# Three normalisations applied on ScalarE instead of VectorE, and a clamp for the replacement values

### What is the reference?

```python
def layernorm(x):                       # over the last axis, 128 wide
    return (x - mean(x)) / sqrt(var(x) + 1e-5)

def gnn(x):                             # x (64, 128, 128); adj (128, 128); W1 128x256, W2 256x512, W3 512x128
    a = adj * adj
    h = relu(a @ (x @ W1))
    h = relu(a @ (h @ W2))
    return a @ (h @ W3)

def experts(h):                         # 8192 tokens of 128; 8 experts, capacity 1280, w1 128x512, w2 512x128
    probs = softmax(h @ gate_w + gate_b)
    idx = argmax(probs)
    pos = ...                           # the token's number among those of its expert; dropped from 1280 on
    y = relu(buf[idx, pos] @ w1 + b1) @ w2 + b2     # buf: tokens gathered by expert
    return nan_to_num(y * prob * kept, nan=0.0, posinf=10000.0, neginf=-10000.0)

x = x + gnn(layernorm(x))
out = x + experts(layernorm(x))
```

### What was edited?

The three normalisations become ScalarE's Identity activation with a scale and a bias per partition, xhat = rstd * x + shift. VectorE computes shift = -mean * rstd in one small instruction for four tiles of a group; the slot row holds the shift in the place of the mean. VectorE's calls of the scaling become calls of the shift, or go; ScalarE gets the scalings at places of its own in its list. In the replacement, y_pos and y_neg and their sum become a clamp of y to -10000..10000 and one instruction that takes the larger of the clamp and the smaller of y and 0.

```diff
-ROW_MEAN, ROW_RSTD, ROW_PROB, ROW_TOKEN, ROW = P, P + 1, P + 2, P + 3, P + 4
+ROW_SHIFT, ROW_RSTD, ROW_PROB, ROW_TOKEN, ROW = P, P + 1, P + 2, P + 3, P + 4
...
             def power1(g):

                 pool.wait_ge(ve1_set, g + 1)
+                if g > 0:
+                    pool.wait_ge(xn_set, GB * g)
...
+            def ln1_apply(g):
+
+                if g > 0:
+                    act.wait_ge(a_done, g)
+                act.wait_ge(shift1_set, g + 1)
+                for j in range(GB):
+                    nc.scalar.activation(xn[:, j, :], xin[g % 2][:, j, :], ACT.Identity, bias=shift1[:, j:j + 1],
+                                         scale=rstd1[:, j:j + 1]).then_inc(xn_set, 1)
+
+            def ln2_apply(g):
+                r = row[g % 2]
+                act.wait_ge(shift2_set, g + 1)
+                for j in range(GB):
+                    nc.scalar.activation(xn2[:, j, :], r[:, j, 0:D], ACT.Identity, bias=r[:, j, ROW_SHIFT:ROW_SHIFT + 1],
+                                         scale=r[:, j, ROW_RSTD:ROW_RSTD + 1]).then_inc(xn2_set, 1)
+
+            def norm(n):
+                r = taken[n % RING]
+                act.wait_ge(taken_in[n % RING], loads_of(n))
+
+                if n > 0:
+                    act.wait_ge(xt_done, n)
+                for t in range(TILES[n]):
+                    op = nc.scalar.activation(xe[:, t, :], r[:, t, 0:D], ACT.Identity,
+                                              bias=r[:, t, ROW_SHIFT:ROW_SHIFT + 1],
+                                              scale=r[:, t, ROW_RSTD:ROW_RSTD + 1])
+                op.then_inc(xe_set, 1)
+
             act.wait_ge(gw1_in, 16)
             high(gw1_h[:, :], gw1[:, :], w_high)
+            ln1_apply(0)
             act.wait_ge(at_done, 1)
             high(at_f[:, :], ps_f[:, 0:P], at_split)
             high(at_h[:, :], ps_f[:, 0:P], at_split)
...
             for j in range(J1):
                 high(gw2_h[:, j, :], gw2[:, j, :], w_high)
+            ln1_apply(1)
             layer_b(0)
...
                 layer_d(i, 2)
+                if not first:
+                    ln2_apply(i - 1)
                 layer_d(i, 3)
+                if last:
+                    norm(0)
                 if not last:
                     layer_b(i + 1, range(1))
                 if not first:
@@ -542,6 +577,8 @@
                     layer_b(i + 1, range(1, 2))
                 if last:
                     xe_high(0)
+                if i + 2 < NG:
+                    ln1_apply(i + 2)
                 if not first:
                     gate_exp(i - 1)
                 layer_e(i)
@@ -551,6 +588,8 @@
                     act.wait_ge(b1_set, 1)
                     hidden(0, 0)
                 layer_e_turned(i)
+                if last:
+                    norm(1)
                 if not last:
                     layer_c(i + 1, range(J1 - 1, J1))
                 if 2 <= i < 2 + E:
@@ -561,11 +600,14 @@
             hidden(0, 1)
             xe_high(1)
+            norm(2)
+            ln2_apply(NG - 1)
             hidden(1, 0)
             gate_t(NG - 1)
             hidden(1, 1)
             gate_exp(NG - 1)
             xe_high(2)
+            norm(3)
             times_prob(0)
             for n in range(2, NB):
                 for piece in range(len(BLOCKS[n])):
@@ -573,6 +615,8 @@
                 if n + 1 < NB:
                     xe_high(n + 1)
                 times_prob(n - 1)
+                if n + 2 < NB:
+                    norm(n + 2)
             times_prob(NB - 1)
...
-            def ln1_apply(g):
-
+            def ln1_shift(g):
+
+                dve.wait_ge(rstd1_set, g + 1)
                 if g > 0:
-                    dve.wait_ge(a_done, g)
-                dve.wait_ge(rstd1_set, g + 1)
-                for j in range(GB):
-                    v.tensor_scalar(xn[:, j, :], xin[g % 2][:, j, :], mv1[:, j, 0:1], rstd1[:, j:j + 1],
-                                    ALU.subtract, ALU.mult).then_inc(xn_set, 1)
+                    dve.wait_ge(xn_set, GB * g)
+                v.scalar_tensor_tensor(shift1[:, :], mv1[:, :, 0], -1.0, rstd1[:, :], ALU.mult, ALU.mult
+                                       ).then_inc(shift1_set, 1)
...
-            def ln2_apply(g):
+            def ln2_shift(g):
                 r = row[g % 2]
                 dve.wait_ge(rstd2_set, g + 1)
-                for j in range(GB):
-                    v.tensor_scalar(xn2[:, j, :], r[:, j, 0:D], r[:, j, ROW_MEAN:ROW_MEAN + 1],
-                                    r[:, j, ROW_RSTD:ROW_RSTD + 1], ALU.subtract, ALU.mult).then_inc(xn2_set, 1)
+                v.scalar_tensor_tensor(r[:, :, ROW_SHIFT], r[:, :, ROW_SHIFT], -1.0, r[:, :, ROW_RSTD], ALU.mult, ALU.mult
+                                       ).then_inc(shift2_set, 1)
 
...
                 dve.wait_ge(w_high, 2 + j)
                 low(gw2_l[:, j, :], gw2[:, j, :], gw2_h[:, j, :], w_low)
-            ln1_apply(1)
+            ln1_shift(1)
             layer_c(0)
             layer_a(1)
...
                 dve.wait_ge(y_set, n + 1)
-                v.tensor_scalar(y_pos[:, t, :], yy[:, t, :], F32_MAX, INF_TO, ALU.is_gt, ALU.mult)
-                v.tensor_scalar(y_neg[:, t, :], yy[:, t, :], -F32_MAX, -INF_TO, ALU.is_lt, ALU.mult
-                                ).then_inc(y_neg_set, 1)
-
+                v.tensor_scalar(y_cut[:, t, :], yy[:, t, :], -INF_TO, INF_TO, ALU.max, ALU.min).then_inc(y_cut_set, 1)
                 v.tensor_scalar(y_bad[:, t, :], yy[:, t, :], 0.0, 0.0, ALU.mult, ALU.add)
-                dve.wait_ge(y_neg_set, n + 1)
-                v.tensor_tensor(y_inf[:, t, :], y_pos[:, t, :], y_neg[:, t, :], ALU.add).then_inc(y_inf_set, 1)
+                dve.wait_ge(y_cut_set, n + 1)
+
+
+                v.scalar_tensor_tensor(y_inf[:, t, :], yy[:, t, :], 0.0, y_cut[:, t, :], ALU.min, ALU.max
+                                       ).then_inc(y_inf_set, 1)
                 dve.wait_ge(y_inf_set, n + 1)
                 v.tensor_copy(res_row[n % YR][:, t], r[:, t, ROW_TOKEN])
                 v.copy_predicated(yy[:, t, :], y_bad[:, t, :].bitcast(U32), y_inf[:, t, :]).then_inc(y_fixed, 1)
...
                 if not first:
-                    ln2_apply(i - 1)
+                    ln2_shift(i - 1)
                 layer_d(i, 2)
                 if first:
                     layer_d(i, 3)
                 if i + 2 < NG:
-                    ln1_apply(i + 2)
+                    ln1_shift(i + 2)
                 if i + 3 < NG:
                     ln1_sums(i + 3)
                 if not first:
@@ -843,7 +874,6 @@
                 if i + 3 < NG:
                     ln1_stats(i + 3)
                 if last:
-                    norm(0)
                     xe_low(0)
                 if not first:
                     route(i - 1)
@@ -851,8 +881,6 @@
                     slot_of(i - 1)
                 if not last:
                     layer_c(i + 1, range(J1 - 1))
-                if last:
-                    norm(1)
                 layer_e(i)
                 if not last:
                     layer_c(i + 1, range(J1 - 1, J1))
@@ -864,25 +892,19 @@
             residual(NG - 1)
             xe_low(1)
             residual_stats(NG - 1)
-            norm(2)
-            ln2_apply(NG - 1)
+            ln2_shift(NG - 1)
             add_bias(0)
             route(NG - 1)
             xe_low(2)
             slot_from_back(NG - 1)
-            norm(3)
             finish(0)
             add_bias(1)
             for n in range(2, NB):
                 if n + 1 < NB:
                     xe_low(n + 1)
-                if n + 2 < NB and n + 2 != HEADS:
-                    norm(n + 2)
                 finish(n - 1)
                 add_bias(n)
-                if n + 2 == HEADS:
-                    norm(n + 2)
             finish(NB - 1)
```

More of the change, by code:

```diff
@@ L34 @@
 LN_EPS = 1e-5
-F32_MAX = 3.4028234663852886e38
 INF_TO = 10000.0
 CAPACITY_FACTOR = 1.25
-ROW_MEAN, ROW_RSTD, ROW_PROB, ROW_TOKEN, ROW = P, P + 1, P + 2, P + 3, P + 4
+ROW_SHIFT, ROW_RSTD, ROW_PROB, ROW_TOKEN, ROW = P, P + 1, P + 2, P + 3, P + 4
 def uses(g):
@@ L124, in adj_gnn_moe_kernel @@
         rstd1 = sb("rstd1", [P, GB])
+        shift1 = sb("shift1", [P, GB])
         xn = sb("xn", [P, GB, D])
@@ L169, in adj_gnn_moe_kernel @@
         y_bad = sb("y_bad", [P, 4, D])
-        y_pos = sb("y_pos", [P, 4, D])
-        y_neg = sb("y_neg", [P, 4, D])
+        y_cut = sb("y_cut", [P, 4, D])
         y_inf = sb("y_inf", [P, 4, D])
@@ L197, in adj_gnn_moe_kernel @@
         w_high, w_low, b1_done, b1_set = sem("w_high"), sem("w_low"), sem("b1_done"), sem("b1_set")
-        ve1_set, rstd1_set, xn_set = sem("ve1_set"), sem("rstd1_set"), sem("xn_set")
+        ve1_set, rstd1_set, shift1_set, xn_set = sem("ve1_set"), sem("rstd1_set"), sem("shift1_set"), sem("xn_set")
         a_done, ax_h_set, ax_l_set = sem("a_done"), sem("ax_h_set"), sem("ax_l_set")
@@ L205, in adj_gnn_moe_kernel @@
```

(8 more changed lines are left out.)

### What did one profiled run look like?

The page is one execution under the profiler, slowest core; times in us unless marked ns, Lnnn a source line. Parts: engine busy times, 40 slices in busy tenths (PEclk is TensorE's granted clock), DMA queues, the critical chain, the costliest instruction groups (busy, mean ns, idle before and its releaser), DMA issues. The chain is left out here.

```text
span 421.2 us, 7416 instructions
## 1 busy us (share of the span) xinstructions
PE 391.9 (93%) x2596; PEld 346.5 (82%) x2596; DVE 328.6 (78%) x1096; ACT 213.2 (51%) x424; POOL 209.1 (50%) x199
## 2 busy tenths in 40 slices
PE   7999999999999999999999999998999999999930
PEld 6888887877877878878888887998898999999930
DVE  5687978979879779779778757975987878787870
ACT  3544543634544444445444453665767575757630
POOL 2112453543534524523523412267778888378774
PEclk9999999999999999999999999999999999999985
DMA  7960433423324135113112015104231221221001
GB/s 232 345 234 2 130 123 100 121 76 108 112 69 121 52 106 145 52 50 93 44 53 60 17 50 150 43 9 133 59 90 32 59 75 52 74 61 52 4 19 32
DMA packets 50196, 36.23 MB, mean 86 GB/s; under 512 B 4644, under 2 KB 44554, under 8 KB 50160
## 3 DMA queue, kind: packets, MB, share of 16 engines
q1 hardware_dynamic: 39216, 25.98, 20.9%
q0 software_dynamic: 4608, 6.64, 4.9%
q10 hardware_dynamic: 6336, 3.15, 2.7%
HBM read 19.52 MB, written 19.17 MB: 92 GB/s over the span
## 5 line engine op out<-in xcount | busy, mean ns | idle before, releaser
L422 POOL DMA_INDIRECT out<-y,res_row x80 | 97.8, 1223 | 31.4 <-issue 23.8
L375 POOL DMA_INDIRECT slots<-row,slot_no x64 | 65.4, 1022 | 66.3 <-DVE slot_no L731 45.0
L514 ACT ACTIVATE hid<-bank,b_t 128x512 f32<-128x512 f32 (+1 forms) x100 | 56.9, 608 | 43.1 <-PE bank L899 42.6
L1075 PE MATMUL bank<-w_sb,hid 128*128 128x128 f32 x640 | 75.3, 275 | 0.0
L1075 PEld LDWEIGHTS bank<-w_sb,hid 128*128 128x128 f32 x640 | 73.3, 192 | 0.0
L471 ACT ACTIVATE h_h<-bank 128x512 fp32r<-128x512 f32 x64 | 38.3, 599 | 57.1 <-PE bank L899 57.1
L348 POOL TENSOR_TENSOR rstd<-ve,minus_half 128x4 f32<-128x4 f32 x16 | 16.6, 1034 | 75.0 <-DVE ve L611 75.0
L895 PE MATMUL bank<-ah_h,gw_h 128*128 128x512 f32 x128 | 53.1, 415 | 0.3 <-DVE h_l L642 0.3
L899 PE MATMUL bank<-ah_l,gw_h 128*128 128x512 f32 x128 | 50.3, 393 | 0.0
L896 PE MATMUL bank<-ah_h,gw_l 128*128 128x512 f32 x128 | 50.0, 391 | 0.0
L642 DVE SCALAR_TENSOR_TENSOR h_l<-bank,h_h 128x512 fp32r<-128x512 f32 x64 | 43.6, 683 | 2.9 <-ACT h_h L471 2.5
(11 more groups left out here) (121 smaller groups left out, 858.6 us busy)
## 6 DMA issues: line engine op xcount, KB each, us to landing
slots<-no_row SPq DMA_DIRECT2D x4, 1320.0 KB, 8.6
row<-in_x SPq DMA_DIRECT2D x16, 256.0 KB, 3.1
out<-row SPq DMA_DIRECT2D x16, 256.0 KB, 3.3
taken<-slots SPq DMA_DIRECT2D x15, 264.0 KB, 3.1
xin<-in_x ACTq DMA_DIRECT2D x12, 256.0 KB, 2.9
w_in<-in_L_ffn_w SPq DMA_DIRECT2D x8, 256.0 KB, 4.5
w_sb<-in_L_ffn_w SPq DMA_DIRECT2D x8, 256.0 KB, 4.7
taken<-slots SPq DMA_DIRECT2D x10, 132.0 KB, 3.1
```

What stands on the lines that cost most here:

```text
L375: nc.gpsimd.indirect_dma_start(out=slots, out_offset=bass.IndirectOffsetOnAxis(slot_no[g % 2][:, j:j + 1], 0), in_=row[g % 2][:, j, :], in ...
L422: nc.gpsimd.indirect_dma_start(out=out_rows, out_offset=bass.IndirectOffsetOnAxis(res_row[n % YR][:, t:t + 1], 0), in_=y[n % YR][:, t, :], ...
L514: nc.scalar.activation(hid[:, k, cols], ps_h[k][:, cols], ACT.Relu, bias=b1_t[:, e * FC + k:e * FC + k + 1]).then_inc(hid_set, 1)
L1075: op = mm(ps_y[n % 2][:, t * P:(t + 1) * P], hid[:, k, t * P:(t + 1) * P], w2_sb[:, e, k, :], start=k == 0 and t == 0, stop=k == FC - 1 an ...
```

### How long did it take before?

| | before |
|---|---|
| time, median of 3 runs | 423.78 us |
| profiled execution: time, span | 422.91 us, 421.2 us |
| TensorE matmul busy | 391.9 us (93%) |
| VectorE busy | 328.6 us (78%) |
| ScalarE busy | 213.2 us (51%) |
| GpSimd busy | 209.1 us (50%) |
| L619, first normalisation, 64 x 128x128 on VectorE | 17.7 us |
| L682, second normalisation, 64 x 128x128 on VectorE | 24.0 us |
| L779, slot rows' normalisation, 80 x 128x128 on VectorE | 22.6 us |
| L422, indirect stores of results, 80 on GpSimd | 97.8 us |

### Faster or slower?

The edit cost 2.8% of the run time.

The changed kernel takes 435.76 us (median of 4 runs, 435.0 to 436.57) against 424.02 us for the kernel before beside it: ratio 1.028, 95% interval 1.0254 to 1.0306. It is slower by about 11.7 us, where 422.0 us was forecast with a range up to 426.5.

The account below looks back on a forecast made before the run. TensorE, busy 93% of the span, was taken as the limit, so only its waits and the two ends count: -5 + 2.7 + 3.2 - 2.5 = -1.6 us, giving 422.0 us, range 417.5 to 426.5.

Parts of the forecast that it names:

- Groups: Graph layers: TensorE's 6.8 us of waits for the expert choice all but go, 0.1 us delay in each of 15 groups; about -5 us.
- Passage to the experts: First block after the heads: its normalisation, waiting for slot rows, holds back ScalarE's evictions about 4.6 us, and TensorE; about +3.2 us.
- Start: Kernel start: first normalisations on ScalarE delay the adjacency copy (about +1.1 us) and the first ReLU; together about +2.7 us.
- End: Last scatters: with one VectorE pass fewer, GpSimd, which is behind, should catch up; about -2.5 us.
- Experts: Expert blocks: ScalarE has room for 1.3 us of normalisation a block, so TensorE's pace stays.

### Why was the prediction wrong?

The main cause of the slower time is the second normalisation on ScalarE. With it alone put back on VectorE the kernel took 424.90 us instead of 435.76, and its 15 measured groups 232.89 us instead of 242.02, with 238.80 before the change. (The groups are the 15 stretches between the first and the last group's output of the third layer.) Two smaller losses add to it: the normalisation that waits for slot rows ahead of ready evictions (with it behind them, 430.71 us) and the first two groups' first normalisation on ScalarE (with them back on VectorE, 430.89 us). With all three undone the kernel took 415.91 us, under the 423.03 us of the kernel before. The profiled span grew by 12.1 us where -1.6 us was forecast; of the 13.7 us between them 8.2 lie in the groups, 2.7 in the passage to the experts, 1.5 at the end and 1.2 at the start.

- **Groups: -5 us was forecast, +3.2 us came. This is the step that failed.** The prediction let four tiles on ScalarE take 1.3 us, fit them ahead of an eviction, and allowed 0.1 us of delay a group. The relief was there: the 6.8 us that TensorE waited for the choice of the expert went, and with the second normalisation on VectorE and only the first off it, the groups gained 5.9 us. But this wait lay in only eight groups, those in which GpSimd splits an expert's weights into a high and a low part; the delay came in all 15. The eight ended even, and the other seven took 3.1 us more. The step failed on the price: the tiles took 1.65 us, because each activation reads a scale and a bias per partition and the row used as a price reads only a scale; they end where TensorE wants to transpose them for the gate, and the whole difference became a wait. With the shift left out, an activation took 391 instead of 483 ns and the groups 5.6 us less; those without the split then took 15.6 us, the same as with the second normalisation on VectorE, so tiles of 1.3 us would have fitted. In the eight groups with the split VectorE's product for the shift took 1.02 us or more instead of the 0.2 us allowed, because GpSimd split the weights at that time; with the split moved, the product took 0.16 us and the groups 2.6 us less. If the two add up, they make 8.2 of the 9.1 us that the second normalisation on ScalarE cost in the groups; the other 0.9 us weren't taken apart.

The Trainium skill, "ScalarE: Activation LUTs", section "What ACT_TABLE_LOAD costs", says that each [128,1] pointer operand adds about 93 ns to an activation; the runs here agree, with 92 ns (483 to 391).

- **Passage to the experts: +3.2 us was forecast, +5.9 us came.** The passage runs from the last group's output to the fifth block of experts, the first that waits for all slot rows. The mechanism was right, and the wait came out as forecast: ScalarE idled 5.4 us for the slot rows with evictions behind, and TensorE waited 4.3 us in one piece, where it had lost 1.3 us before. Moving that normalisation behind the evictions took 5.1 us off the passage. Left out were two things. After the wait the clock granted to TensorE averaged 0.59 and then 0.69 for 4.9 us, which made the two pieces of work after it (12 matmuls and 16) take 2.43 and 2.41 us instead of 1.42 and 1.71: about 1.7 us, which went with the wait. And TensorE reached the wait 1.35 us later behind the last group's output than it had passed that point before (25.84 against 24.49 us), in part because the last group's gate waits for its second normalisation as in the groups; with the second normalisation on VectorE it got there 0.9 us sooner, waited 0.8 us less, and the passage was 1.8 us shorter.

- **Start: +2.7 us was forecast, +3.9 us came in the profiled execution, and 4.9 us by the times with the first two groups' first normalisation put back on VectorE.** The two waits were foreseen, for the adjacency's copy and for the first ReLU. The first graph matmul came 1.6 us later (6.91 to 8.47) where 1.1 was forecast, and the ReLU 4.3 us later (10.60 to 14.87) where 3.1 was: the tiles took 1.65 us instead of the 1.1 and 1.3 reckoned with, and the second shift waited 0.30 us for GpSimd's inverse square root, which the forecast left out. The rest, between 3.9 and 4.9 us, stays open. This start varies, 28.1 to 31.1 us in the executions profiled with these tiles on ScalarE, against 25.1 to 25.7 us in those without, and in the three longest the granted clock fell below 1.00.

- **End: -2.5 us was forecast, -1.0 us came.** GpSimd was to catch up with its stores, once a VectorE pass that stretched them was gone. They did get shorter, 1.06 us instead of 1.22 on average, and GpSimd did catch up, in the middle: at the sixteenth of the 21 blocks its first store came 0.80 us behind the result instead of 3.71. But the last three blocks, of four, two and two tiles, get ready 3 us apart, less than four stores take (1.27 us each), so the last block's stores were 3.70 us behind, against 3.23 before. What shortened the end was a chain from TensorE's end to the last result that is 1.3 us shorter (7.05 to 5.71 us).

- **Experts: no change was forecast, and none came.** A block keeps 6.8 us with 1.64 us of normalisation a block on ScalarE: TensorE sets the pace there.

### What carries over to other kernels?

Price an instruction by a row with the same operands, not only the same shape: on ScalarE a scale and a bias per partition cost more than a scale. Before moving work to an idle engine, follow its program order: what waits there for DMA or for another engine holds up everything behind it, and slack counts only up to the instruction that the limiting engine waits for next. A move can be right in one place and wrong in another; here 14 groups' first normalisation paid and the second one did not.

### What did the runs show of the hardware that was not expected?

- A second operand per partition lengthened a 128x128 activation from 391 to 483 ns, and four in a row from 1.28 to 1.65 us.
- VectorE's product of 128x4 elements, 0.16 us by itself, took 1.02 us when GpSimd subtracted two 128x512 tiles at the same time, and ended 0.03 us after GpSimd did (135.05 and 135.02). The Trainium skill, "GPSIMD Engine Reference", section "Specifications", says that GpSimd shares its SBUF interfaces with VectorE and contends with VectorE instructions that have two SBUF inputs; this product has two, and the traces agree.
- After a gap of 4.3 us in TensorE's work the granted clock was 0.59, then 0.69, and 1.00 again from 306 on. Starts with the longer waits showed it too: 0.68 and 0.76 between 6 and 18 us with the second normalisation on VectorE, but 1.00 in the changed kernel's profile with nearly the same waits. Why one start lost the clock and another did not stays open.
